# Splitting FFN weights in the scan stage, and products over all 128 rows, in an eight-core SSM and expert kernel

### What is the reference?

```python
def ssm(ctx, z):                       # per sequence: 256 steps, 256 channels, 16 states
    x = silu(causal_conv4(ctx @ in_proj_w.T) + conv_b)
    dt_low, Bm, Cm = split(x @ x_proj_w.T)             # 8, 16, 16
    dt = softplus(dt_low @ dt_proj_w.T + dt_proj_b)
    A = -exp(A_log)
    for t in range(256):
        state = state * exp(dt[t] * A) + (dt[t] * x[t]) * Bm[t]
        y[t] = (state * Cm[t]).sum() + D * x[t]
    return y * silu(z)

def ffn(x):                            # 32 experts of 96 units, the best 8 of each token
    w = masked_softmax_of_top8(x @ gate_w.T)           # 256 tokens x 32
    h = silu(x @ w_gate[e].T) * (x @ w_up[e].T) * w[:, e]
    return sum over e of h @ w_down[e].T

x = x + tanh(g_xattn) * ssm(ctx, layernorm(x))
out = x + tanh(g_ffn) * ffn(layernorm(x))
```

### What does the change do?

Wc's two operands and the bias lie in a tile of 128 rows that VectorE fills with zeros first (the load of the 8 rows waits for that); the products for Wc and for the bias contract over all 128 rows instead of 8 and 1. Two of five products with zeros behind them go. ScalarE splits the high parts of chunk 0 and of gate of chunk 1 by halves, one half ahead of each of the scan passes 5, 6 and 7; GpSimd makes chunk 0's low part of gate between passes 5 and 6. GpSimd also makes the low part of up for chunk 2, which VectorE made, and VectorE makes the low part of the last down chunk, which GpSimd made.

```diff
-        dtw = sb("dtw", [RANK, 3, DI])
+        dtw = sb("dtw", [P, 3, DI])
-        ones = sb("ones", [1, L])
+        row = sb("row", [P, L])
 # gpsimd
             for s in range(5, STEPS):
                 leave_both(s)
+                if s == 5:
+                    split_low(0, 0, low_gate)
-            split_low(0, 0, low_gate)
             split_low(0, 1, low_up_early)
             split_low(1, 0, low_gate)
             split_low(1, 1, low_up_early)
             for c in range(CHUNKS):
                 if c + 2 < CHUNKS:
                     split_low(c + 2, 0, low_gate)
-                split_low_down(c)
+                if c == 0:
+                    split_low(2, 1, low_up_early)
+                if c + 1 < CHUNKS:
+                    split_low_down(c)
 # scalar
-            act.dma_start(dtw[:, :], dt_w).then_inc(dtw_in, 16)
+            act.wait_ge(dtw_clear, 1)
+            act.dma_start(dtw[0:RANK, :, :], dt_w).then_inc(dtw_in, 16)
...
+            split_high(0, 0, 1)
             for s in range(5, STEPS):
                 hist_decay(s)
                 for n in range(PAIR * s, PAIR * (s + 1)):
                     own_decay(n)
+                if s < STEPS - 1:
+                    split_high((s - 4) // 2, (s - 4) % 2, 1)
...
-            split_high(0)
+            split_high(1, 1, 1)
             act.wait_ge(tg_ready, 1)
             act.wait_ge(szT_psum, 1)
             nc.scalar.activation(szT[:, :], pszT, ACT.Identity, scale=tg[:, 0:1]).then_inc(szT_ready, 1)
-            split_high(1)
             split_high_down(0)
             split_high(2)
             split_high(3)
 # vector
-            nc.vector.memset(ones[:, :], 1.0).then_inc(ones_set, 1)
+            nc.vector.memset(dtw[:, :, :].rearrange("p i d -> p (i d)"), 0.0).then_inc(dtw_clear, 1)
+            nc.vector.memset(row[:, :], 0.0).then_inc(row_clear, 1)
+            dve.wait_ge(row_clear, 1)
+            nc.vector.memset(row[0:1, :], 1.0).then_inc(row_set, 1)
...
             weighted(0)
-            split_low(2)
             for c in range(CHUNKS):
...
                 if c + 3 < CHUNKS:
                     split_low(c + 3)
+                elif c + 3 == CHUNKS:
+                    dve.wait_ge(high_down, CHUNKS)
+                    nc.vector.tensor_tensor(wd_parts(CHUNKS - 1)[:, 1, :, :], wd[:, M - CM:, :],
+                                            wd_parts(CHUNKS - 1)[:, 0, :, :], ALU.subtract).then_inc(last_low_down, 1)
 # tensor
             for h in range(H):
-                mm(pv(h), dtw[0:1, 2, h * P:(h + 1) * P], ones[:, :], start=True, stop=False)
-            keep_awake(7, 1)
-            for n in range(2, 2 * TAPS - 2):
+                mm(pv(h), dtw[:, 2, h * P:(h + 1) * P], row[:, :], start=True, stop=False)
+            for n in range(3, 2 * TAPS - 2):
                 pe.wait_ge(tap_done, n)
                 keep_awake(7, 1)
```

More of the change, by code:

```diff
@@ L225, in build @@
         out_sent = sem("out_sent")
-        zeros_set, ones_set, pow_set, ev_zero, dA_zero, eps_set = (
-            sem("zeros_set"), sem("ones_set"), sem("pow_set"), sem("ev_zero"), sem("dA_zero"), sem("eps_set"))
+        zeros_set, row_set, row_clear, dtw_clear, pow_set, ev_zero, dA_zero, eps_set = (
+            sem("zeros_set"), sem("row_set"), sem("row_clear"), sem("dtw_clear"), sem("pow_set"), sem("ev_zero"), sem("dA_zero"), sem("eps_set"))
         tg_ready, A_exp, A_ready, conv_half = sem("tg_ready"), sem("A_exp"), sem("A_ready"), sem("conv_half")
@@ L267, in build @@
         xhi0_ready, xhi1_ready, xlo_ready = sem("xhi0_ready"), sem("xhi1_ready"), sem("xlo_ready")
+        last_low_down = sem("last_low_down")
         high_done, low_gate, low_up, low_up_early, high_down, low_down, hT_low = (
@@ L371, in leave_both, with split_low @@
                     ALU.mult).then_inc(ED_ready, H)
+            def split_low(c, w, ready):
+                pool.wait_ge(high_done, 2 * c + w + 1)
+                hi, lo = slot(c)[:, 0, w, :, :], slot(c)[:, 1, w, :, :]
+                nc.gpsimd.tensor_tensor(lo.rearrange("p k c -> p (k c)"),
+                                        wgu[:, c, w, :, :].rearrange("p k c -> p (k c)"),
+                                        hi.rearrange("p k c -> p (k c)"), ALU.subtract).then_inc(ready, 1)
             pool.wait_ge(duT_kept, 1)
@@ L526, in _, with split_high @@
             own_decay(9)
[L527 to L532, removed]
+            def split_high(c, first=0, n=2):
                 act.wait_ge(gu_in[c], 16)
@@ L538, in split_high @@
                     act.wait_ge(y_added, STEPS)
-                nc.scalar.activation(slot(c)[:, 0, :, :, :].rearrange("p w k c -> p (w k c)"),
-                                     wgu[:, c, :, :, :].rearrange("p w k c -> p (w k c)"),
-                                     ACT.Copy).then_inc(high_done, 1)
+                nc.scalar.activation(slot(c)[:, 0, first:first + n, :, :].rearrange("p w k c -> p (w k c)"),
+                                     wgu[:, c, first:first + n, :, :].rearrange("p w k c -> p (w k c)"),
+                                     ACT.Copy).then_inc(high_done, n)
+            split_high(0, 0, 1)
+            for s in range(5, STEPS):
+                hist_decay(s)
+                for n in range(PAIR * s, PAIR * (s + 1)):
+                    own_decay(n)
+                if s < STEPS - 1:
+                    split_high((s - 4) // 2, (s - 4) % 2, 1)
             def split_high_down(c):
@@ L784, in split_low @@
             def split_low(c):
-                dve.wait_ge(high_done, c + 1)
+                dve.wait_ge(high_done, 2 * (c + 1))
                 hi, lo = slot(c)[:, 0, 1, :, :], slot(c)[:, 1, 1, :, :]
@@ L839, in _ @@
             pe.wait_ge(dtw_in, 16)
-            pe.wait_ge(ones_set, 1)
+            pe.wait_ge(row_set, 1)
             for k in range(H):
@@ L1029, in gate_up @@
                         pe.wait_ge(h_done, c - 1)
-                    pe.wait_ge(high_done, c + 1)
-                    if w and c >= 2:
-                        pe.wait_ge(low_up, c - 1)
+                    pe.wait_ge(high_done, 2 * c + w + 1)
+                    if w and c >= 3:
+                        pe.wait_ge(low_up, c - 2)
                     else:
@@ L1055, in down @@
             def down(c):
-                pe.wait_ge(low_down, c + 1)
+                if c + 1 < CHUNKS:
+                    pe.wait_ge(low_down, c + 1)
+                else:
+                    pe.wait_ge(last_low_down, 1)
                 pe.wait_ge(hT_kept, c + 1)
```

### What does the profiler show before the change?

How to read it: one execution, slowest core, us unless ns; L and a number is a source line. 1 busy time by engine, 2 the same in 40 slices (tenths; PEclk the granted TensorE clock), 3 DMA queues, 4 the chain that set the end, 5 groups by cost and what they waited for, 6 DMA issues and landing times.

```text
span 75.3 us, 1362 instructions; the slowest of 8 cores (72.4 to 75.3 us)
## 1 busy us (share of the span) xinstructions
PE 68.6 (91%) x433; PEld 49.1 (65%) x433; DVE 54.5 (72%) x117; ACT 53.0 (70%) x110; POOL 56.9 (76%) x62
## 2 busy tenths in 40 slices
PE   5999999979999999999978779995999999999950
PEld 2375478857679799899843236653867768677830
DVE  1017794889999389799996478499994979975630
ACT  2326577899999582787999957899878984733300
POOL 2061995594789687661599999999999999999600
PEclk9999999999997589999999999999999999999998
DMA  0889999998999999993000000000000000000002
GB/s 21 238 181 283 343 313 320 356 300 279 340 372 340 383 316 304 372 344 147 4 9 0 0 0 0 0 0 0 0 0 0 0 9 0 0 0 0 0 0 70
DMA packets 2438, 10.62 MB, mean 141 GB/s; under 512 B 376, under 2 KB 888, under 8 KB 2176
## 3 DMA queue, kind: packets, MB, share of 16 engines
q1 hardware_dynamic: 2416, 10.52, 42.8%
q10 hardware_dynamic: 16, 0.02, 0.1%
HBM read 10.41 MB, written 0.13 MB: 140 GB/s over the span
## 4 chain that ended last, share of the span: by engine, by line
PE 62%; ACT 16%; DVE 10%; issue 6%; POOL 2%; DVEq 0%; POOLq 0%; ACTq 0%
PE ps L1063 10%; PE ps L829 7%; PE ps L925 7%; ACT early L539 7%; PE ps L935 6%; PE ps L1039 5%; PE ps L1040 5%; PE ps L1043 5%; PE ps L1052 3%; DVE early L788 3%; PE ps L945 2%; PE ps L837 2%; DVE ps L674 2%; PE ps L856 2%; PE ps L896 2%
## 5 line engine op out<-in xcount | busy, mean ns | idle before, releaser
L829 PE MATMUL ps<-zeros 128*128 128x512 bf16 x37 | 12.2, 436 | 1.9 <-POOL zeros L301 0.9
L368 POOL TENSOR_TENSOR ET<-ET,duT 128x512 f32<-128x512 f32 x6 | 7.7, 1275 | 4.7 <-ACT ET L490 4.7
L312 POOL TENSOR_TENSOR diagA<-ident,Aneg 128x256 f32<-128x256 f32 x14 | 8.2, 614 | 3.5 <-DVE Aneg L610 3.5
L392 POOL TENSOR_TENSOR early<-wgu,early 128x768 f16<-128x768 f32 x6 | 9.7, 1652 | 0.9 <-ACT early L539 0.9
L801 DVE SCALAR_TENSOR_TENSOR softplus<-ps,we,softplus 128x96 f32<-128x96 f32 x32 | 7.9, 305 | 1.9 <-ACT softplus L581 1.1
L706 DVE TENSOR_TENSOR_SCAN X<-dA,ps 128x512 f32<-128x512 f32 x7 | 8.5, 1217 | 0.5 <-PE ps L935 0.4
L496 ACT ACTIVATE dA<-dt,Aneg 128x127 f32<-128x127 f32 x28 | 8.8, 389 | 0.0
L925 PE MATMUL ps<-diagA,tail 128*128 128x256 f32 x28 | 8.4, 426 | 0.0
L829 PEld LDWEIGHTS ps<-zeros 128*128 128x128 bf16 x37 | 3.6, 111 | 7.0 <-issue 2.3
L935 PEld LDWEIGHTS ps<-Bh,ET 128*128 128x128 f32 x56 | 7.2, 200 | 1.0 <-DVE ps L694 0.5
L935 PE MATMUL ps<-Bh,ET 128*128 128x1 f32 x56 | 7.2, 249 | 0.2
(11 more groups left out here) (158 smaller groups left out, 170.8 us busy)
## 6 DMA issues: line engine op xcount, KB each, us to landing
wgu<-w_gu SPq DMA_DIRECT2D x8, 768.0 KB, 17.1
wd<-w_dn SPq DMA_DIRECT2D x2, 1536.0 KB, 19.4
pk<-first SPq DMA_DIRECT2D x1, 280.0 KB, 3.1
xzs<-xz SPq DMA_DIRECT2D x1, 256.0 KB, 3.9
pk<-later SPq DMA_DIRECT2D x1, 193.0 KB, 4.5
xrs<-xr SPq DMA_DIRECT2D x1, 128.0 KB, 14.9
out<-softplus SPq DMA_DIRECT2D x1, 128.0 KB, 1.7
ident<-eye SPq DMA_DIRECT2D x1, 64.0 KB, 2.8
```

What stands on the lines that cost most here:

```text
L312: nc.gpsimd.tensor_tensor(diagA[:, h, i:i + PAIR, :], ident[:, :].unsqueeze(1).to_broadcast([P, PAIR, P]), Aneg[:, h * NS + PAIR * s:h * N ...
L392: nc.gpsimd.tensor_tensor(lo.rearrange("p k c -> p (k c)"), wgu[:, c, w, :, :].rearrange("p k c -> p (k c)"), hi.rearrange("p k c -> p (k ...
L829: ins = mm(ps[:, bank, :], zeros[:, :].to_broadcast([P, P]), zeros[:, :].to_broadcast([P, 512]), start=True, stop=True, skip_group_check=True)
```

### What were the times without the change?

| | |
|---|---|
| median of 3 runs | 77.2 us (77.09 to 78.68) |
| profiled execution | 77.07 us, span of its slowest core 75.3 us |
| busy share on that core | TensorE 91%, GpSimd 76%, VectorE 72%, ScalarE 70% |
| spans of cores 0 to 7 | 72.8, 74.6, 75.1, 72.7, 75.3, 72.6, 74.5, 72.4 us |
| mean granted TensorE clock, cores 0 to 7 | 1.000, 0.977, 0.977, 0.999, 0.974, 0.996, 0.977, 0.999 |
| chain that ended last, by engine | TensorE 62%, ScalarE 16%, VectorE 10%, issue 6%, GpSimd 2% |
| one split of 768 columns on GpSimd | 1,652 ns (mean) |
| a split of 1536 columns on ScalarE | 1,474 ns (mean) |

### What did the forecast say?

Three places bind: zero products in the front, ScalarE's splits before the norm, VectorE's chunk 2 split in the expert stage. Gains of 0.4, 0.1 and 0.8 less 0.2 us sum to about 1.1; with clock effects, 75.6 us, between 73.3 and 76.4.

### Faster or slower?

Run time went down by 1.2%.

The changed kernel takes 76.34 us (median of 4 runs, 76.23 to 78.25) against 77.25 us for the kernel before: a ratio of 0.9883, with a 95% interval of 0.9838 to 0.9928. It is faster by 1.2%, inside the 2% band.

What follows compares the result with a forecast made beforehand.

Steps and rivals of the forecast that it cites:

- the likelier class: Whole kernel: faster by over 2%, given a chance of 0.52, against 0.44 for within 2%.
- Front: Before the scans: two of TensorE's five products with zeros (1.26 us) leave the chain of waits, gaining 0.4 us.
- Norm: ScalarE before the norm's logarithm: three half splits (about 0.74 us each) leave its late queue, but only 0.1 us is gained.
- the delay of the exponentials: ScalarE between scan passes: two of the moved half splits delay an exponential by some 0.3 us, leaving little gain.
- Expert stage: VectorE's split of chunk 2's up moves to GpSimd: gain 0.8 us, less perhaps 0.2 us at the last weighting.
- The wait at chunk 2: Expert stage: VectorE's split of up, 2.15 us beside GpSimd's, holds TensorE 0.78 us; GpSimd would have it ready near 45 us.
- Clock: TensorE's granted clock: full rows may keep the early fall away; one late fall among eight cores likely remains.
- no fall left: Case in which no core has a fall of the granted clock: about 73.3 us.
- one fall left: Case in which one fall of the granted clock remains among the eight cores: about 75.9 us.

### Why was the prediction right in direction and range, and wrong in two of its terms?

**The main cause of the measured outcome.** A fall is a stretch in which the granted clock goes down to the lower of TensorE's two levels, 1.2 GHz: early between 6 and 15 us, late between 20 and 28 us. Before and after the change the slowest core is one with a fall. The kernel gained 0.9 us, and on a core with a late fall this is made up of the front (up to the first absolute value on ScalarE), about 0.6 us, and of the norm (the layer norm ahead of the experts), 0.3 us. The expert stage, where most was to be had, gained nothing: TensorE no longer waits for VectorE's split at chunk 2, but waits just as long for the last weighting (the expert weights times the hidden values), which now stands behind VectorE's new split of the last down chunk. From the product that opens the down sum to the last hidden transposes it took 21.0 us before and after. With that one split back on GpSimd it took 20.08 us on every core, and the kernel 75.07 instead of 76.34 us.

**The forecast.** 75.6 us between 73.3 and 76.4, with faster by over 2% put a little above within 2%. The time, 76.34 us, is faster by 1.2%, so the likelier class did not come, and it lies at the upper end of the range. That it lies inside is in part luck: the front and the norm gave 0.43 us more than forecast and offset most of the 0.6 us that the expert stage did not give. With the expert stage alone missed it would have been 77.25 - 0.5 = 76.75 us, outside.

**Front: right, the size too small on late cores.** It was forecast that two of five products with zeros go from the chain, for 0.4 us. The way from the end of the projection to the first absolute value went from 5.60 to 4.98 us where the projection ended late, and from 5.40 to 5.08 where it ended earlier. With 8 rows and 1 row, but three products with zeros, it was 5.07 to 5.10 us on five of the six cores without a fall, and 5.33 on the sixth. So where the projection ends early the gain comes from the products taken away, not from the rows. On the two cores where it ended as late as on the slowest core of before (6.20 and 6.31 us) the way was 5.33 and 5.10 us, against 4.98 with full rows: there the rows, or the load that they delay, may give 0.1 to 0.3 us of the 0.6.

**Norm: the step that failed is the delay of the exponentials.** It was argued that the half splits between the passes would push an exponential by 0.3 us and leave 0.1 us. They do fill ScalarE's idle time (an exponential follows the half split without a gap), but the delay cost nothing. The last scan's exponentials were there at 35.45 us and TensorE's part of its input at 37.24, while VectorE was at the product of the pass before until 37.33 and started the scan at 37.34. From the first absolute value to the variance a core without a fall takes 28.8 us before and after. The whole 0.31 us stayed; with the moved splits alone the kernel took 76.93 us, 0.33 less than the kernel before.

**Expert stage: the mis-sized term.** The wait at chunk 2 was read rightly: chunk 2's up part was ready on GpSimd at 43.7 us and was read from 49.6 us on. What the new split on VectorE would cost where it meets the last weighting was put at 0.2 us; it measured 0.9 us, all that the wait at chunk 2 gave. The split stands ahead of the weighting in VectorE's order and meets GpSimd's split of the down chunk before: it took 2.03 us where VectorE's splits take 1.03 us when they start first. The Trainium skill, SBUF — State Buffer, section "SBUF: two separate sides", says that VectorE and GpSimd share ports under an exclusive lock, for which an instruction of VectorE with two inputs in SBUF waits until one of GpSimd that reads SBUF and started first has ended. The trace agrees: the split started at 66.14 us, GpSimd's ran from 65.71 to 67.35, and VectorE ended 0.82 us behind that, near the 1.03 us of a split that starts first. An estimate from these rows: in 1.03 us the split would have ended at 67.17, when the weighting's inputs had just come (67.1), so nearly the whole cost is this meeting; no run parts it from the order alone. The forecast had read such a meeting at chunk 2 and left it out here. GpSimd needed no relief: before, its last split ended at 70.89 us, 0.60 ahead of the product that reads it, and with the split back it ended 0.55 ahead.

**Clock: right on the falls, not on the time without one.** It was forecast that full rows may keep the early fall away and that one late fall would be left and set the time. Over three profiles of each kind, 7 of 24 cores fell in the front behind products of 8 rows and 1 row, and none of 24 behind products of 128 rows. But the rows moved the time little: going back to narrow rows gave 76.49 against 76.34 us, as a core with a late fall is as long as one with an early fall. Six products with zeros more, put around the first products of one column each, took the late fall from all cores, and with them the kernel took 75.22 us. For no fall left the forecast said 73.3 us. Besides the 0.5 us that these products cost and the 0.6 us that the expert stage did not give, the input projection ended at 6.2 to 6.4 us on the five longest cores of that run, where cores without a fall had ended it by 5.6 us before; the forecast had no term for this. For one fall left the forecast said 75.9 us, though its own terms, 0.4 + 0.1 + 0.6 = 1.1 us, would have given 76.1: the other 0.2 us had no row behind them. As measured on a core with a late fall the terms are 0.62 + 0.31 + 0.0 = 0.93 us, and 77.25 - 0.93 = 76.32 us, against 76.34.

### What carries over to other kernels?

A split moved to an engine that looks free must be placed by what stands behind it in that engine's order and by what the other engine runs beside it: here a split of 1 us alone, 2 us beside GpSimd's, ahead of the last short instruction that TensorE waits for cost as much as the wait that the other move had taken away, while the engine that gave it up stood idle. When the slowest of eight cores is slow by a fall of the clock, first list which stretch falls on which core: curing one of two falls does not move the maximum, and a few products with zeros in the stretch ahead of the other can be worth more than they cost.

### What was not expected of the hardware?

- In the stretch in which the late fall begins (20 to 24 us, on core 5 of the changed kernel) TensorE is recorded busy 3.92 of 4.00 us, some 1.6 us of it with one-column products, and the granted clock still fell to the lower level near 22.9 us. Cores 2 to 4, which kept 1.00, were as busy there (3.90 to 3.93 us), so this share does not tell which cores fall; what does stays open. Behind the fall the exponents of the next pass took 1.92 us where a core without a fall took 1.03. The Trainium skill, TensorE: Matmul & The Clock Gate, section "HAM oscillation — how this bites in real kernels", tells of such falls at waits for a load and thin work; here the records show no wait of that kind, and a busy engine.
- The input projection is the same work on every core, started at 4.1 to 4.4 us, and yet ended anywhere from 5.14 to 6.21 us over the cores of the two kernels' profiles (1.14 us long on core 3 of before, 1.94 us on core 4). The view shows a granted clock of 1.00 on both, but the trace's clock records begin only at 4.27 us on core 3 and at 6.59 us on core 4, when the projection is over; over the cores whose first record comes after 4.2 us, the later it comes, the later the projection ends. The lower clock until then would fit (1.94 us is 1.87 times the shortest, 1.04 us on core 7 of before; the exponents' 1.92 us is 1.86 times 1.03), but no record shows it. That shifts what follows by up to 1 us, whichever kernel runs.
- Clearing the tile first delays the load of the 8 rows: on a core where the projection ended at 5.50 us, the product for Wc waited 1.13 us for it, until 6.63 us. From the end of the projection to the first absolute value it took 5.75 us, against 5.40 on cores with an early end before: such cores lose in the front all that the two products with zeros gave, and 0.35 us more. This was seen with the last down split back on GpSimd; those were not the slowest cores.

```profile
6.63 1.13 PE L851 MATMUL ps<-dtw 128*128 128x256 f32 x4 [1.13 <-DMA dtw<-dt_w]
```
